# One visit for all four key tiles: grouping the products with V in a fused six-layer transformer kernel

## The chip, the cores and the metric

One NeuronCore of a Trainium2 chip runs one program. The metric is device time in microseconds (us), as the median of several executions. The engines are named as the profile names them: PE is TensorE, DVE is VectorE, ACT is ScalarE, POOL is GpSimd, and SP is SyncE, which here issues nearly all transfers. PEld is PE's loading of weights.

## The reference

The input x is 8 sequences of 512 tokens with 128 features in float32. Eight residual layers follow, four of them attention with 16 heads of 8 features:

```python
x = x + rope_attention(ln(x))       # "rope":  all keys
x = x + rwkv_ffn(ln(x))
x = x + bits_attention(ln(x))       # "bits":  tanh scores + bit biases, causal
x = x + rwkv_ffn(ln(x))
x = x + flat_attention(ln(x))       # "flat":  heads cut across the flattened (8, 512, 128)
x = x + moe(ln(x))                  # shared expert and 8 routed ones
x = x + alibi_attention(ln(x))      # "alibi": causal, linear bias
x = x + moe(ln(x))
# each attention:
attn = softmax(q @ k.T + bias)      # float32
out  = attn @ v                     # "products with V"
```

## The kernel before, in words

Attention is cut into 32 runs, one for a kind of attention and a sequence: rope for sequences 0 to 3, then bits, then flat for the same four; rope, bits and flat for sequences 4 to 7; then alibi for all eight. A run has four groups `G` of four heads, so there are 128 groups.

The order of work on each engine is written out by hand. Every engine walks the same list of ticks, 16 ticks to a group, and issues at each tick what is due there. Nothing is reordered at run time: an engine that waits holds all that stands behind it in its own list.

For one group of rope, flat or alibi the steps are these. `max_tile` (line 1144) multiplies queries with keys on PE into one of `RB = 4` banks of `ps_max`; `reduce_max` (line 2020, the instruction at line 2024) reads that bank on DVE for the row maxima. `max_rows` and `take_max_rows` turn the maxima around, and SP writes them as two more rows into the stack of queries. 28 ticks (`LAG`) after the first step, `scores` (line 1188) multiplies keys with queries again, now with the maxima taken off, into one of `SB = 3` banks of `ps_st`, and `from_scores` (line 1381, the instruction at line 1390) takes the exponential on ACT into one of `P_RING` tiles `probs`. Rope and flat have 16 such units in a group, one at each tick, four for each of the four tiles of 128 keys. Bits and alibi are causal and have 11. Bits has no maxima: its bias is made by `bias_tile` and added on DVE (line 2047).

`times_v` (line 1220, the matmul at line 1234) is the product with V. For a tile of 128 keys it issues four matmuls, one for each head, side by side in the four column quarters of the array; the profile counts two records for each, because the operands are float32. They add into the one bank `ps_o`. The function takes `visit(G)` key tiles in a row: one in bits, and `PV_KT` in the other kinds. After each key tile it raises `pv_done` by one. The table `pv_at` (lines 383 to 387) says when a visit is due: a visit that ends at key tile `last` comes `PV_LAG - 3` ticks after the last unit of that tile, and the one that ends at the last tile comes at tick `16 G + 12 + PV_LAG`, that is `16 G + 22`. With `PV_KT = 2` the first visit of a rope or flat group is due at `16 G + 14` and the second at `16 G + 22`; in alibi they are due at `16 G + 17` and `16 G + 22`. Four steps of DVE (`outputs`, line 2051) start one tick after the second visit: a transposition of `ps_o` (line 2059), a reciprocal, and the scaling. Before its first product a visit waits until that transposition of the group before has read the bank.

Three buffers hold the loop together. A unit `e` writes `probs[e % P_RING]`, and ACT waits at line 1388 until `pv_done` shows that the unit `P_RING` places earlier has been used. `q_ring` and `k_ring` hold the stacks of queries and keys of `RING` groups; SP loads the stack of group `G` (`load_stacks`, line 831, transfers at lines 850 to 860) when it is written to memory and when the scores of group `G - RING` are done, at tick `16 (G - RING) + 17 + LAG`, which is `16 G - 35` with five stacks. The first matmul that reads it is at tick `16 G`. And `ps_max` is also the bank of everything else.

Everything else is layer norms, projections, feed-forward layers, the routed experts. They are chains of steps (named "side" in the code) spread over the ticks, on all engines, and a PE step among them that needs ACT, DVE or POOL first makes PE wait in place.

Of the kernel before, what the change touches and what calls it, by code (L numbers as in the profile page):

```python
# [42 lines left out]
BIAS_AT, BIAS_LAG, EXP_LAG = 1, 2, 4  # L43
PV_LAG = 10
POST_LAG = 2 + PV_LAG
RING = 5
HQ_RING = 4
V_RING = 4
XN_DVE, XN_AT = 3, 5
P_RING = 18  # L50
PV_KT = 2
RB, SB = 4, 3
LAST_GATE = 11
BIAS_ROWS = 3 + 2 * E * HID // D
# [31 lines left out]
class Alloc:  # L86
# [5 lines left out]
    def sb(self, name, shape, dt=F32):  # L92
        return self.ctx.enter_context(self.nc.sbuf_tensor(self.tag + name, shape, dt))
# [4 lines left out]
    def sem(self, name):  # L98
        s = self.ctx.enter_context(self.nc.semaphore(self.tag + name))
        self.sems.append(s)  # L100
        return s
# [40 lines left out]
def setup(nc, d, w, al):  # L142
# [44 lines left out]

    w.q_ring = sb("q_ring", [P, RING, GH * T], BF16)
    w.k_ring = sb("k_ring", [P, RING, GH * T], BF16)
    w.vx = sb("vx", [P, V_RING, TT, H, HD + 1])  # L190
# [18 lines left out]
    w.scatter_idx = sb("scatter_idx", [P, 2, 2, MT], U32)  # L209
    w.probs = sb("probs", [P, P_RING, T])  # L210
    w.rest_loads = rest
# [91 lines left out]
def layers(nc, d, w, x_in, mids, shareds, outs, tag):  # L303
# [4 lines left out]
    def kind_of(G):  # L308
        return runs[groups[G][0]][0]
# [17 lines left out]
    def units(G):  # L327

        if causal(kind_of(G)):
            return ([(kt, [j]) for kt in range(2) for j in range(GH)] + [(2, [0, 1]), (2, [2, 3])]  # L330
                    + [(3, [0, 1, 2, 3])])
        return [(kt, [j]) for kt in range(TT) for j in range(GH)]
# [4 lines left out]
    def queries(G, kt):  # L337
        return T - (P * kt if causal(kind_of(G)) else 0)
# [40 lines left out]
    def visit(G):  # L379

        return 1 if kind_of(G) == "bits" else PV_KT

# [36 lines left out]
    def chain_end(s, n):  # L419
        first, pace = windows[s, n]  # L420
        return int(first + pace * chain_steps(n)) + 1
# [69 lines left out]
    for G, (r, g) in enumerate(groups):  # L491
        kind, s, a = runs[r]
        written = chain_end(s, PRODUCER[a])
        load_at.setdefault(max(written, 16 * (G - RING) + 17 + LAG, 0), []).append(G)
        if kind == "bits":
            bias_load_at.setdefault(max(written, 16 * (G - HQ_RING) + 17 + LAG), []).append(G)

    def loads_of(G):

        return {"flat": 2 * NPART, "alibi": 3 + NPART}.get(kind_of(G), 1 + NPART)  # L500

    def loaded(G):

        return 16 * sum(loads_of(g) for g in range(G % RING, G + 1, RING))

    with ExitStack() as ctx:
# [65 lines left out]
        max_row = [sb(f"max_row{i}", [2 * GH, T], BF16) for i in range(2)]  # L572
        probs = [w.probs[:, i, :] for i in range(P_RING)]
        o_t = sb("o_t", [P, QB, 32])
# [73 lines left out]

        stack_in = [sem(f"stack_in{i}") for i in range(RING)]
        hq_in = [sem(f"hq_in{i}") for i in range(HQ_RING)]  # L650
# [36 lines left out]
        def stack_of(ring, G, rows):  # L687

            view = ring[0:rows, G % RING, :]
            if kind_of(G) == "flat":  # L690
# [44 lines left out]
        with nc.Block() as block:  # L735
# [185 lines left out]
            def _(pe):  # L921
# [298 lines left out]
                def times_v(G, kt):  # L1220
# [8 lines left out]
                    for k in range(kt, kt + visit(G)):  # L1229
                        n_q = queries(G, k)  # L1230
                        for j in range(GH):
# [3 lines left out]
                                                    vx[:, r % V_RING, k, GH * g + j, :],  # L1235
                                                    probs[unit_no[G, i] % P_RING][:, at:at + n_q],
                                                    start=(k == 0), stop=(k == TT - 1))
# [23 lines left out]
            def _(act):  # L1261
# [119 lines left out]
                def from_scores(G, i, function):  # L1381

                    e, (kt, heads) = unit_no[G, i], units(G)[i]
                    n = queries(G, kt) * len(heads)
                    if e >= P_RING:

                        G_, i_ = all_units[e - P_RING]
                        act.wait_ge(pv_done, TT * G_ + units(G_)[i_][0] + 1)
                    act.wait_ge(st_ps, e + 1)
                    return nc.scalar.activation(probs[e % P_RING][:, 0:n], ps_st[:, e % SB, 0:n], function)  # L1390

# [840 lines left out]
```

## Time and profile before

| | |
|---|---|
| device time, median of 3 (range) | 2097.39 us (2094.68 to 2101.88) |
| the profiled execution | 2109.92 us, span 2108.1 us |
| PE busy | 1804.4 us, 86% of the span |
| DVE busy | 1623.5 us, 77% |
| ACT busy | 1227.0 us, 58% |
| POOL busy | 587.3 us, 28% |
| granted TensorE clock, mean | 0.935 of full speed |

A row of instructions gives the line of code, engine, operation, tile written and tile read, how many, the busy time and the mean of one in ns, and after the bar the engine's idle time just before them, with what ended it. A timeline row gives the start and the duration in us, and in brackets the idle time before it with what ended it. Matmuls overlap in the pipe, so a row's duration is longer than the distance to the next start; distances between starts are what they cost.

### The profile page before, as it was taken

Reading aid. Unit: us, or ns where it says so; the run is one execution under the profiler, and the core shown is the slowest. Engines: PE = TensorE matmul, PEld = TensorE weight load, DVE = VectorE, ACT = ScalarE, POOL = GpSimd, SP = SyncE. Lnnn points to the kernel's source line nnn. Section 1 sums busy time; section 2 is a strip of 40 time slices with the busy share of each in tenths; the row PEclk is TensorE's granted clock in tenths of the full one; section 3 lists DMA queues with packets and bytes.
Section 4 is the critical chain, followed back from the end, with each engine's and each line's share of the span. In section 5 each row is a group of like instructions: output and inputs, shape, how many; then the busy total and the mean of one; then the engine's idle time right before and its main releaser. Section 6 shows DMA issues by size and latency. Waiting matters only on the chain.

```text
span 2108.1 us, 43562 instructions
## 1 busy us (share of the span) xinstructions
PE 1804.4 (86%) x15933; PEld 796.5 (38%) x15933; DVE 1623.5 (77%) x3795; ACT 1227.0 (58%) x2413; POOL 587.3 (28%) x709
## 2 busy tenths in 40 slices
PE   3998988998998889887888898998888889988884
PEld 1332324443333332232333443333334545555542
DVE  7998857888888888787766878887876767777763
ACT  0566668996665455454557997665554535554450
POOL 2332333332221122233333342222212322223203
PEclk7999999998999899999999999999999989998995
DMA  4212133342122112111133432122121312221101
GB/s 132 65 59 63 51 93 105 105 127 59 51 56 65 55 56 70 57 47 51 51 86 105 113 100 70 52 67 65 56 73 57 89 40 90 88 89 60 58 24 19
DMA packets 127800, 148.73 MB, mean 71 GB/s; under 512 B 43213, under 2 KB 104321, under 8 KB 127585
## 3 DMA queue, kind: packets, MB, share of 16 engines
q1 hardware_dynamic: 124798, 143.79, 23.2%
q0 software_dynamic: 768, 1.31, 0.4%
q8 instruction: 127, 2.08, 0.4%
q10 hardware_dynamic: 2020, 0.83, 0.2%
q14 instruction: 87, 0.70, 0.1%
HBM read 101.65 MB, written 43.71 MB: 69 GB/s over the span
## 4 chain that ended last, share of the span: by engine, by line
PE 46%; DVE 29%; ACT 10%; issue 8%; POOL 4%; DMA 2%; ACTq 0%; SPq 0%; POOLq 0%; DVEq 0%
DVE n_neg_max L2024 13%; PE n_ps_o L1234 12%; PE n_ps_st L710 5%; PE n_ps_max L710 5%; ACT w_probs L1390 4%; PE n_ps_max L966 4%; PE n_ps_max L707 3%; ACT w_probs L1405 2%; PE n_ps_st L707 2%; DVE n_o_t L2059 2%; DVE n_stats L1622 2%; PE n_ps_max L1020 1%; DVE w_probs L2047 1%; PE n_ps_max L956 1%; ACT n_xnT L1277 1%
## 5 line engine op out<-in xcount | busy, mean ns | idle before, releaser
L1390 ACT ACTIVATE w_probs<-n_ps_st 128x512 f32<-128x512 f32 (+1 forms) x1728 | 958.2, 589 | 738.0 <-PE n_ps_st L710 288.4
L2024 DVE TENSOR_REDUCE n_neg_max<-n_ps_max 128x1 f32<-128x512 f32 x1376 | 880.8, 664 | 272.5 <-PE n_ps_max L1156 98.9
L710 PE MATMUL n_ps_st<-w_q_ring,w_k_ring 98*128 98x512 bf16 (+7 forms) x1536 | 471.8, 338 | 8.7 <-ACT w_probs L1390 7.6
L1234 PE MATMUL n_ps_o<-w_probs,w_vx 128*9 128x512 f32 (+3 forms) x4096 | 449.1, 547 | 6.6 <-DVE n_o_t L2059 3.5
L710 PE MATMUL n_ps_max<-w_k_ring,w_q_ring 96*128 96x512 bf16 (+3 forms) x1024 | 345.2, 355 | 46.1 <-DVE n_neg_max L2024 22.2
L2047 DVE SCALAR_TENSOR_TENSOR w_probs<-w_probs,w_alpha,n_ps_max 128x512 f32<-128x512 f32 (+1 forms) x352 | 237.3, 685 | 79.1 <-ACT w_probs L1390 52.6
L1447 POOL TENSOR_TENSOR n_ve<-n_mv,w_eps 128x4 f32<-128x4 f32 x80 | 15.9, 199 | 826.0 <-DVE n_mv L1627 678.1
L707 PE MATMUL n_ps_max<-w_k_ring,w_q_ring 96*32 96x512 bf16 x2048 | 217.3, 402 | 27.8 <-DVE n_neg_max L2024 12.2
L1405 ACT ACTIVATE w_probs<-w_probs 128x512 f32<-128x512 f32 (+1 forms) x352 | 219.1, 622 | 5.3 <-DVE w_probs L2047 4.4
L707 PE MATMUL n_ps_st<-w_q_ring,w_k_ring 98*32 98x512 bf16 x2048 | 213.2, 398 | 0.0
L710 PEld LDWEIGHTS n_ps_st<-w_q_ring,w_k_ring 98*128 98x128 bf16 (+1 forms) x1536 | 147.2, 101 | 147.6 <-ACT w_probs L1390 51.0
L710 PEld LDWEIGHTS n_ps_max<-w_k_ring,w_q_ring 96*128 96x128 bf16 x1024 | 101.6, 100 | 241.2 <-DVE n_neg_max L2024 91.4
L1234 PEld LDWEIGHTS n_ps_o<-w_probs,w_vx 128*9 128x9 f32 x4096 | 88.9, 93 | 222.5 <-issue 166.0
L1182 PE MATMUL n_ps_max<-n_hq_ring,n_hk_stack 117*128 117x256 bf16 (+3 forms) x512 | 141.7, 309 | 3.1 <-ACT n_xnT L1277 0.9
L707 PEld LDWEIGHTS n_ps_max<-w_k_ring,w_q_ring 96*32 96x32 bf16 x2048 | 60.1, 98 | 142.1 <-DVE n_neg_max L2024 59.4
L2059 DVE STREAM_TRANSPOSE n_o_t<-n_ps_o 128x512 f32<-128x512 f32 x128 | 90.3, 705 | 26.6 <-PE n_ps_o L1234 26.4
L1216 PE MATMUL n_ps_st<-w_mask_kq,w_ident_bf 128*128 128x128 bf16 x512 | 103.1, 226 | 0.0
L1462 POOL CAST n_k_parts<-n_k 128x512 bf16<-128x512 f32 (+1 forms) x40 | 24.4, 609 | 280.7 <-ACT n_k L1317 122.4
L1184 PE MATMUL n_ps_max<-w_mask_kq,w_ident_bf 128*128 128x128 bf16 x512 | 101.9, 224 | 0.0
L1156 PE MATMUL n_ps_max<-w_mask_qk,w_ident_bf 128*128 128x128 bf16 x512 | 101.2, 223 | 0.0
L956 PE MATMUL n_ps_max<-w_ident,n_xn 128*128 128x128 f32 x256 | 43.7, 295 | 50.5 <-DVE n_xn L1633 50.2
L1449 POOL TENSOR_TENSOR n_rstd<-n_ve,w_neg_half 128x4 f32<-128x4 f32 x80 | 82.0, 1025 | 6.3
(289 smaller groups left out, 2145.7 us busy)
## 6 DMA issues: line engine op xcount, KB each, us to landing
w_q_ring<-q_scratch SPq DMA_DIRECT2D x384, 96.0 KB
w_k_ring<-k_scratch SPq DMA_DIRECT2D x96, 288.0 KB
n_hq_ring<-u_scratch SPq DMA_DIRECT2D x96, 156.0 KB
k_scratch<-n_k_parts SPq DMA_DIRECT2D x32, 384.0 KB, 3.6
q_scratch<-n_q_parts SPq DMA_DIRECT2D x32, 384.0 KB, 3.2
w_k_ring<-k_scratch SPq DMA_DIRECT2D x96, 96.0 KB
u_scratch<-n_k_parts SPq DMA_DIRECT2D x8, 288.0 KB
u_scratch<-n_k_parts SPq DMA_DIRECT2D x24, 96.0 KB
```

The costliest lines, as they stand in the source:

```text
L707: last = nc.tensor.matmul(out[32 * u:32 * u + 32], stack[:, 4 * t + u, 32 * j:32 * j + 32], moving, start=True, stop=stop)
L710: return nc.tensor.matmul(out, stack[:, j, P * t:P * t + P], moving, start=True, stop=stop)
L1156: last = nc.tensor.matmul(out[:, keys - P:keys], w.ident_bf[:], w.mask_qk[:], start=False, stop=True)
L1182: nc.tensor.matmul(out[:, n_q * m:n_q * m + n_q], hk_stack[:, n % 2, q0:q0 + P], hq_ring[:, G % HQ_RING, T * j + q0:T * j + T], start=True ...
L1184: last = nc.tensor.matmul(out[:, n_q * m:n_q * m + P], w.ident_bf[:], w.mask_kq[:], start=False, stop=True)
L1216: last = nc.tensor.matmul(out[:, n_q * m:n_q * m + P], w.ident_bf[:], w.mask_kq[:], start=False, stop=True)
L1234: last = nc.tensor.matmul(ps_o[32 * j:32 * j + HD + 1, T - n_q:T], vx[:, r % V_RING, k, GH * g + j, :], probs[unit_no[G, i] % P_RING][:, a ...
L1390: return nc.scalar.activation(probs[e % P_RING][:, 0:n], ps_st[:, e % SB, 0:n], function)
L1405: nc.scalar.activation(probs[e % P_RING][:, 0:n], probs[e % P_RING][:, 0:n], ACT.Exp).then_inc(exp_done, 1)
L2024: v.tensor_reduce(neg_max[:, n % 2, qt, heads[0]:heads[-1] + 1], ps_max[:, r % RB, 0:keys * len(heads)].rearrange("p (j k) -> p j k", k=keys),
L2047: v.scalar_tensor_tensor(out=probs[e % P_RING][:, 0:n], in0=probs[e % P_RING][:, 0:n], scalar=w.alpha[:, 0:1], in1=ps_max[:, r % RB, 0:n], ...
L2059: v.transpose(o_t[:].rearrange("p b e -> p (b e)"), ps_o[:]).then_inc(o_read, 1)
```

## The change

Three constants change. The four key tiles of a group are taken by one call of `times_v`, with 16 matmuls in a row (32 records), in rope, flat and alibi; the due time of that call is the one of the former second visit, tick `16 G + 22`. Bits keeps its visits of one tile. The ring of probability tiles grows from 18 to 22, and the rings of stacks shrink from five groups to four, so the load of a stack is due at tick `16 G - 19`. The four extra tiles take 8 KB of a partition, and the two rings give 8 KB back.

```diff
-RING = 5
+RING = 4
 HQ_RING = 4
 V_RING = 4
 XN_DVE, XN_AT = 3, 5
-P_RING = 18
-PV_KT = 2
+P_RING = 22
+PV_KT = 4
```

## Rows read from the trace of the kernel before

**Rows 1.** The page: busy time by engine, and the granted clock in 40 slices.

```profile
PE 1804.4 (86%) x15933; PEld 796.5 (38%) x15933; DVE 1623.5 (77%) x3795; ACT 1227.0 (58%) x2413; POOL 587.3 (28%) x709
...
PEclk7999999998999899999999999999999989998995
```

**Rows 2.** The page: the chain that ended last, shares of the span by engine.

```profile
PE 46%; DVE 29%; ACT 10%; issue 8%; POOL 4%; DMA 2%; ACTq 0%; SPq 0%; POOLq 0%; DVEq 0%
```

**Rows 3.** The page: the costliest groups of instructions, with idle time and releaser.

```profile
L1390 ACT ACTIVATE w_probs<-n_ps_st 128x512 f32<-128x512 f32 (+1 forms) x1728 | 958.2, 589 | 738.0 <-PE n_ps_st L710 288.4
L2024 DVE TENSOR_REDUCE n_neg_max<-n_ps_max 128x1 f32<-128x512 f32 x1376 | 880.8, 664 | 272.5 <-PE n_ps_max L1156 98.9
```

**Rows 4.** PE's timeline in rope, around a first visit (start, duration, instruction).

```profile
216.85 0.39 PE L710 MATMUL n_ps_max<-w_k_ring,w_q_ring 96*128 96x512 bf16 x1
217.07 0.38 PE L710 MATMUL n_ps_st<-w_q_ring,w_k_ring 98*128 98x512 bf16 x1
217.38 1.91 PE L1234 MATMUL n_ps_o<-w_probs,w_vx 128*9 128x512 f32 x16
219.22 0.38 PE L1043 MATMUL n_ps_max<-w_w_r,n_mid 128*128 128x128 f32 x1
```

**Rows 5.** PE's timeline in flat: a visit between matmuls in column quarters.

```profile
1353.20 1.89 PE L1234 MATMUL n_ps_o<-w_probs,w_vx 128*9 128x512 f32 x16
1354.92 0.39 PE L707 MATMUL n_ps_max<-w_k_ring,w_q_ring 96*32 96x512 bf16 x4
```

**Rows 6.** PE's timeline in alibi: two visits of a group, and the last group's.

```profile
1803.24 1.69 PE L1234 MATMUL n_ps_o<-w_probs,w_vx 128*9 128x512 f32 x16
1804.86 0.39 PE L710 MATMUL n_ps_max<-w_k_ring,w_q_ring 96*128 96x512 bf16 x1
...
1807.16 0.84 PE L1234 MATMUL n_ps_o<-w_probs,w_vx 128*9 128x256 f32 x16
1807.93 0.34 PE L710 MATMUL n_ps_st<-w_q_ring,w_k_ring 98*128 98x384 bf16 x1
...
2047.80 2.34 PE L1234 MATMUL n_ps_o<-w_probs,w_vx 128*9 128x512 f32 x32
2050.07 0.39 PE L1008 MATMUL n_ps_max<-w_bias,w_ones 3*128 3x512 bf16 x1
```

**Rows 7.** DVE's timeline, a rope run, 203 to 270 us: idle at the visits.

```profile
205.82 0.69 DVE L2024 TENSOR_REDUCE n_neg_max<-n_ps_max 128x1 f32<-128x512 f32 x1 [2.23 <-PE n_ps_max L710]
...
220.63 1.89 DVE L2024 TENSOR_REDUCE n_neg_max<-n_ps_max 128x1 f32<-128x512 f32 x3 [1.45 <-PE n_ps_max L710]
...
247.82 0.69 DVE L2024 TENSOR_REDUCE n_neg_max<-n_ps_max 128x1 f32<-128x512 f32 x1 [2.52 <-PE n_ps_max L710]
...
255.87 2.48 DVE L2024 TENSOR_REDUCE n_neg_max<-n_ps_max 128x1 f32<-128x512 f32 x4 [1.52 <-PE n_ps_max L710]
...
262.81 0.67 DVE L2024 TENSOR_REDUCE n_neg_max<-n_ps_max 128x1 f32<-128x512 f32 x1
```

**Rows 8.** PE's timeline, after the last second visit of the same rope run.

```profile
260.91 0.39 PE L710 MATMUL n_ps_max<-w_k_ring,w_q_ring 96*128 96x512 bf16 x1
```

**Rows 9.** DVE's timeline, a flat run, 1338 to 1398 us: idle at the visits.

```profile
1342.41 0.69 DVE L2024 TENSOR_REDUCE n_neg_max<-n_ps_max 128x1 f32<-128x512 f32 x1 [0.71 <-PE n_ps_max L707]
...
1363.45 0.69 DVE L2024 TENSOR_REDUCE n_neg_max<-n_ps_max 128x1 f32<-128x512 f32 x1 [1.30 <-PE n_ps_max L707]
...
1378.41 0.69 DVE L2024 TENSOR_REDUCE n_neg_max<-n_ps_max 128x1 f32<-128x512 f32 x1 [0.58 <-PE n_ps_max L707]
...
1387.26 3.08 DVE L2024 TENSOR_REDUCE n_neg_max<-n_ps_max 128x1 f32<-128x512 f32 x5 [1.30 <-PE n_ps_max L707]
```

**Rows 10.** SP's timeline: a stack's load, and PE's first matmul on it.

```profile
32.00 0.88 SPq L855 DMA_DIRECT2D w_k_ring<-k_scratch  x1
...
38.04 1.89 PE L710 MATMUL n_ps_max<-w_k_ring,w_q_ring 96*128 96x512 bf16 x4 [5.51 <-DMA w_q_ring<-q_scratch]
```

**Rows 11.** PE's timeline in flat: a visit at the lower clock.

```profile
774.28 3.59 PE L1234 MATMUL n_ps_o<-w_probs,w_vx 128*9 128x512 f32 x16
```

## The prediction

> **What bounds the kernel now.** I read the page's engine shares first. PE is busy for 86% of the span, DVE for 77%, ACT for 58% [rows 1]. No engine is full, so the next view is the chain that ended last: PE carries 46% of it and DVE 29% [rows 2]. The chain hops between the two. The groups of instructions say why: DVE's reductions of maxima were preceded by 272.5 us of idle time, ended by PE's matmuls, while ACT's exponentials were preceded by 738.0 us [rows 3]. ACT has room and follows PE. PE and DVE starve each other in turn, because only four banks lie between them. The timelines show where: each time PE makes a visit to V it produces no maxima for 1.8 us, and DVE often runs dry just then, for 1.45 us at 220.63 or 1.52 us at 255.87 [rows 7].
>
> This gives an exact way to count. DVE's own work does not change, so any change of the span is the change of DVE's total idle time. It is enough to say at which visits DVE idles less and at which more.
>
> **What the change does on PE.** In rope two ordinary matmuls start 0.22 us apart (216.85, 217.07), but a visit starts 0.31 us after the matmul ahead of it, and from its start to the next matmul pass 1.84 us [rows 4]. In flat, where the neighbours work in column quarters too, a visit costs 1.72 us from start to next start [rows 5]. So the two key tiles themselves cost 1.72 us, and going into and out of the quarters costs 0.09 + 0.12 = about 0.2 us, in rope and, with the same full-width neighbours, in alibi. Alibi has a direct check: the two visits of a group cost 1.62 and 0.77 us, together 2.39, while in the last group all four tiles already follow one another and cost 2.27 [rows 6]; with the entry saved that is 0.2 us again. The change takes one entry and exit from each of 32 rope and 32 alibi groups: 64 x 0.2 = 13 us less work for PE. Flat gains nothing here.
>
> The rows thus show an extra cost on both sides of a visit only where the width changes. The Trainium skill, TensorEngine Tiling (Array Packing), Tiling Modes, states the cause: changing the tiling mode drains the engine. By that rule alone the whole change would be worth those 13 us, the second case below.
>
> **What it does to DVE.** The merged visit is one block of 1.84 + 1.72 = 3.56 us in rope, 3.44 in flat and about 2.3 in alibi. DVE can bridge at most four banks, at some 0.6 us for one (1.89 us for three at 220.63 [rows 7]) about 2.4 us, plus side work. So the rope and flat block is longer than what the banks can hold, even when all are full; the two shorter visits were not. The former first visit disappears, and with it the idle time that DVE had there, at most 1.84 us; the former second visit becomes 1.72 us longer (1.50 in alibi, 2.27 - 0.77), and DVE idles for what it has no tiles for.
>
> A rope run, 203 to 270 us [rows 7]. First visits at 202.9, 217.4, 234.8 and 253.6 end in idle times of 2.23, 1.45, none and 1.52 us: 5.2 us saved. The second visit at 244.7 leaves DVE dry for 2.52 us already, the one at 227.6 for less: 1.72 us more each. At 259.1 the next maximum is finished at 260.91 + 0.39 = 261.30 [rows 8] and DVE comes to it at 262.81, so 1.5 us are in hand and 0.2 us are added. At 210.0 DVE does not idle either; between 0.2 and 1.72 us I take the middle, 1.0. Together 4.6 us: the run gains 0.6 us.
>
> A flat run, 1338 to 1398 us [rows 9]. The first of its four first visits leaves 0.71 us and the last 1.30, the two between 0.3 together: 2.3 saved. Second visits at 1361.3 and 1376.2 are already followed by idle time (1.30, 0.58): 1.72 more each. The other two, without idle time, get 1.0 each, bounds as before. Together 5.4: the run loses 3.1 us, bounds 1.5 and 4.6.
>
> I counted all merged groups so along the two timelines, each second visit with its own reserve as at 259.1: 93 pairs of visits, which is all of rope and flat and 29 of 32 in alibi (the row that groups these reductions is L2024's [rows 3]). Idle saved against idle added: rope 32.1 against 39.8, flat 31.7 against 44.5, alibi 27.3 against 28.7. That is 7.7 + 12.8 + 1.5 (scaled to 32) = **22 us lost**.
>
> The count leaves out that PE has 13 us less to do and, where the first visit fell on a busy DVE, stands ahead afterwards as far as the banks allow. I credit the 13 us whole and no more: where a first visit covers the time of a side step that PE must wait for, PE without it only comes earlier and waits longer. So 22 - 13 = **9 us more**.
>
> **The other parts.** *The wait of ACT.* With 22 tiles, unit 6 of a group takes the place of a unit of the group before that the first key tile of the merged visit still reads, and both are due at the same tick. ACT thus waits at line 1388 for the first quarter of the visit, about 0.86 us (half of 1.72). Behind it in ACT's list stand the next exponentials and ACT's side steps of that tick. PE needs none of them before its block is over, 2.6 us later, and ACT is idle for 42% of the span [rows 1]: I take zero. If that cover were gone, at most 64 x 0.86 = 55 us; nothing in the rows points there. In alibi 22 tiles are two whole groups, so nothing waits.
>
> *The stacks.* A load is due at `16 G - 19` instead of `16 G - 35`. A run of 64 ticks lasts 65.9 us (visits at 202.9 and 268.8), so a tick is 1.03 us and 19 ticks are 19.6 us. The first load was issued at 32.00 and its data let PE start at 38.04 [rows 10]: 6 us, issue of four transfers included. 13 us remain. SP's list keeps its order otherwise; its wait for the scores sits one tick behind PE as before, and behind it stand the same writes of maxima and side transfers. Zero, with a bound of 0 to 6 us.
>
> *DVE's output steps* come behind the visit in DVE's list, due at the same tick as before; their wait is part of the idle time counted above. The last group's visits were adjacent already [rows 6], so the end of the program does not change.
>
> **The clock.** The granted clock is below 9 tenths in six slices [rows 1], and a visit at the lower level, 1.2 instead of 2.4 GHz, lasts 3.59 us, not 1.89 [rows 5, 11]: 1.7 us more. Longer waits between blocks could bring more such stretches, denser blocks fewer; I put it at zero, with ten such visits (17 us) to either side. The Trainium skill, TensorE: Matmul & The Clock Gate, Part 1, says that the gate falls back to half rate when PE has idled; by it the waits that lose their cover would push towards the fourth case.
>
> **The rivals and the chances.** The profiled execution took 2109.92 us, span 2108.1 and 1.8 around it, 0.6% over the median of 2097.39. I apply differences to the median. A measurement of this kernel can tell about 0.3%, 6.3 us, from no change.
>
> 1. *Forecast, 0.33:* DVE starves at the long block, PE's savings pay part: +9, **2106 us**, its own range 2097 to 2116.
> 2. *PE sets the pace, 0.23:* side work fills DVE's gaps, and the 13 us come through: 2084 us. For it: PE holds the larger part of the chain. Against it: DVE's 272.5 us of idle time are already there at visits half as long.
> 3. *Nothing to be seen, 0.25:* the two accounts cancel, 2097 us; it would also be the result if the merged visits fell where DVE has reserves, as at 259.1.
> 4. *Slower by more, 0.19:* the 22 us come in full and ten more visits' worth falls to the lower clock: 22 + 17 = +39, 2136 us. It decides as soon as PE's first wait after a block is longer than the visit that used to cover it.
>
> That the visits are not merged at all has no chance: `pv_at` then has one entry for a group.
>
> The third case and about a sixth of the forecast's lie within 0.3% (up to 2103.7). Faster 0.23, same 0.30, slower 0.47. The range goes from a little under the second case to a little under the fourth: 2081 to 2134.
>
> **What would show it.** In the profile after: 32 records to a visit and 96 visits fewer; in rope 3.56 us from a visit's start to the next matmul, and 13 us less of PE's chain on entries and exits. If I am right, the idle time before DVE's reductions grows from 272.5 us by 10 to 25, and every rope and flat visit is followed by an idle row. If it falls, PE set the pace. A wait on transfers of stacks ahead of `max_tile`, other than at the start, would show the fourth stack missed; idle ACT rows released by line 1234 that PE then waits for would show the probability ring too small. A mean clock below 0.925 would put the loss on the clock.

## The result, and the profile after

| kernel | median of runs | profiled execution | span | mean clock | PE / DVE / ACT busy |
|---|---|---|---|---|---|
| before | 2099.64 us | 2109.92 us | 2108.1 us | 0.935 | 86 / 77 / 58% |
| after | 2192.68 us | 2176.59 us | 2174.8 us | 0.919 | 84 / 75 / 57% |

The change makes the kernel slower: ratio 1.0417, 95% interval 1.0318 to 1.0515. The forecast was 2106 us with a range up to 2134, so the sign of the likeliest case was right and its size was not: +93 us where +9 was forecast, and beyond the slowest case too. The profiled execution is the fastest of four after the change, so the two profiles differ by 66.7 us only.

The page of the kernel after, lines that answer to [rows 1 to 3] (busy time by engine, granted clock in 40 slices, the chain by engine, and the groups with busy time, mean ns and the idle time before them):

```profile
PE 1835.3 (84%) x15933; PEld 818.5 (38%) x15933; DVE 1627.8 (75%) x3795; ACT 1230.0 (57%) x2413; POOL 586.9 (27%) x709
...
PEclk7999999999999899899989999988989889999995
...
PE 48%; DVE 26%; ACT 9%; issue 8%; POOL 4%; DMA 3%; ACTq 0%; SPq 0%; POOLq 0%; DVEq 0%
...
L1390 ACT ACTIVATE w_probs<-n_ps_st 128x512 f32<-128x512 f32 (+1 forms) x1728 | 963.2, 589 | 799.9 <-PE n_ps_st L710 274.6
L2024 DVE TENSOR_REDUCE n_neg_max<-n_ps_max 128x1 f32<-128x512 f32 x1376 | 880.8, 665 | 288.8 <-PE n_ps_max L710 117.5
...
L2059 DVE STREAM_TRANSPOSE n_o_t<-n_ps_o 128x512 f32<-128x512 f32 x128 | 90.7, 708 | 64.7 <-PE n_ps_o L1234 64.7
```

L2059 in the kernel before:

```profile
L2059 DVE STREAM_TRANSPOSE n_o_t<-n_ps_o 128x512 f32<-128x512 f32 x128 | 90.3, 705 | 26.6 <-PE n_ps_o L1234 26.4
```

Three things are to be seen. PE carries more of the chain and DVE less. L2024's idle time grew from 272.5 to 288.8 us, by 16.3, inside the 10 to 25 that the prediction named as a sign that it is right, though the loss is ten times the forecast; L2059, DVE's transpose of a group's outputs, had 26.6 us before and has 64.7 now. And more slices of the clock line are below 9: ten after, six before.

PE's timeline of the kernel after: a merged visit in rope, one in flat and one in alibi, each with the matmul that follows (start, duration, instruction):

```profile
240.90 3.62 PE L1234 MATMUL n_ps_o<-w_probs,w_vx 128*9 128x512 f32 x32
244.45 0.39 PE L710 MATMUL n_ps_max<-w_k_ring,w_q_ring 96*128 96x512 bf16 x1
...
1385.34 3.61 PE L1234 MATMUL n_ps_o<-w_probs,w_vx 128*9 128x512 f32 x32
1388.78 0.39 PE L707 MATMUL n_ps_max<-w_k_ring,w_q_ring 96*32 96x512 bf16 x4
...
1866.80 2.34 PE L1234 MATMUL n_ps_o<-w_probs,w_vx 128*9 128x512 f32 x32
1869.08 0.34 PE L710 MATMUL n_ps_st<-w_q_ring,w_k_ring 98*128 98x384 bf16 x1
```

A block lasts 3.55, 3.44 and 2.28 us from start to next start; 3.56, 3.44 and about 2.3 were forecast from [rows 4 to 6]. So the blocks have the length that was foreseen; what was not foreseen lies elsewhere.

PE's timeline further on in the same rope run shows where (in brackets the wait before, and what ended it). First the kernel before, around a first visit:

```profile
234.30 0.39 PE L710 MATMUL n_ps_max<-w_k_ring,w_q_ring 96*128 96x512 bf16 x1 [0.19 <-DVE n_neg_max L2024]
234.52 0.38 PE L710 MATMUL n_ps_st<-w_q_ring,w_k_ring 98*128 98x512 bf16 x1
234.83 1.90 PE L1234 MATMUL n_ps_o<-w_probs,w_vx 128*9 128x512 f32 x16
236.67 0.39 PE L710 MATMUL n_ps_max<-w_k_ring,w_q_ring 96*128 96x512 bf16 x1
236.90 0.38 PE L710 MATMUL n_ps_st<-w_q_ring,w_k_ring 98*128 98x512 bf16 x1
237.12 0.60 PE L956 MATMUL n_ps_max<-w_ident,n_xn 128*128 128x128 f32 x4
237.55 0.38 PE L710 MATMUL n_ps_max<-w_k_ring,w_q_ring 96*128 96x512 bf16 x1
...
239.38 1.13 PE L966 MATMUL n_ps_max<-n_xnT,w_b_wT 128*128 128x512 f32 x2 [0.79 <-ACT n_xnT L1277]
```

Then the kernel after, the same steps:

```profile
249.36 0.39 PE L710 MATMUL n_ps_max<-w_k_ring,w_q_ring 96*128 96x512 bf16 x1 [0.19 <-DVE n_neg_max L2024]
249.59 0.38 PE L710 MATMUL n_ps_st<-w_q_ring,w_k_ring 98*128 98x512 bf16 x1
249.96 0.39 PE L710 MATMUL n_ps_max<-w_k_ring,w_q_ring 96*128 96x512 bf16 x1
250.19 0.38 PE L710 MATMUL n_ps_st<-w_q_ring,w_k_ring 98*128 98x512 bf16 x1
251.92 1.12 PE L956 MATMUL n_ps_max<-w_ident,n_xn 128*128 128x128 f32 x4 [1.35 <-DVE n_xn L1633]
252.83 0.63 PE L710 MATMUL n_ps_max<-w_k_ring,w_q_ring 96*128 96x512 bf16 x1
...
255.12 2.08 PE L966 MATMUL n_ps_max<-n_xnT,w_b_wT 128*128 128x512 f32 x2 [0.37 <-ACT n_xnT L1277]
256.99 0.63 PE L710 MATMUL n_ps_max<-w_k_ring,w_q_ring 96*128 96x512 bf16 x1
```

The first visit stood between the pairs of matmuls that are now at 249.36 and 249.96. Before, L956 starts two matmuls behind the visit without a wait, 2.82 us after the start of the first pair. Now it starts 2.56 us after it. Leaving out 1.84 us of work brings it forward by 0.26 us only; for the rest PE waits, 1.35 us, for DVE's normalised rows. Within this wait the granted clock falls, and until 261.25 it is at its lower level, 1.2 GHz (0.50 of full speed from 251.90 to 261.25): an ordinary matmul takes 0.63 us instead of 0.38, and L966 2.08 instead of 1.13.

This is not one place alone. In 95 groups the first visit stood by itself. From the matmul behind that place to the end of the second visit, summed over the 95, PE's list ran at the lower clock for 47 us before and 218 us after, by the granted clock of the two traces, and PE's waits there grew from 69 to 128 us. From the second visit to the next group's first place the time at the lower clock went down, from 117 to 41 us. A single wait does not decide: PE has 92 waits of 1 us or more at the full clock before and 91 after, and in 26 and 34 of them the clock falls during the wait or within 1.5 us behind it.

DVE's timeline over the same microseconds:

```profile
244.88 0.69 DVE L2024 TENSOR_REDUCE n_neg_max<-n_ps_max 128x1 f32<-128x512 f32 x1 [2.08 <-PE n_ps_max L710]
245.49 0.70 DVE L2059 STREAM_TRANSPOSE n_o_t<-n_ps_o 128x512 f32<-128x512 f32 x1
...
257.66 0.69 DVE L2024 TENSOR_REDUCE n_neg_max<-n_ps_max 128x1 f32<-128x512 f32 x1 [2.08 <-PE n_ps_max L710]
...
261.07 0.69 DVE L2024 TENSOR_REDUCE n_neg_max<-n_ps_max 128x1 f32<-128x512 f32 x1 [1.66 <-PE n_ps_max L710]
```

At 244.88 it idles for the merged visit, 1.72 us more than the 0.36 us before the same reduction in the kernel before (229.81), just what the prediction adds. At 257.66 and 261.07 there is no visit at all: DVE idles for PE's slow side steps, 2.08 and 1.66 us where the kernel before has 0.97 (240.76) and 0.41 (242.67).

The view of waits of the kernel after holds two that were absent or small before (engine, line, what it waited for: us in total, times, longest; the second had 26.4 us in 9 waits):

```profile
ACT w_probs L1390 <- PE n_ps_o L1234: 71.7, 61, 3.5
...
DVE n_o_t L2059 <- PE n_ps_o L1234: 64.7, 32, 11.7
```

### The profile page after: what moved, and what is told of

Its sections match the earlier page's. It is cut to its first block, busy times and chain, and to the rows that moved or that the text cites. A ratio compares the mean times of both kernels' runs of the same rounds, so it can differ in the third digit from the quotient of the medians.

```text
span 2174.8 us, 43558 instructions
## 1 busy us (share of the span) xinstructions
PE 1835.3 (84%) x15933; PEld 818.5 (38%) x15933; DVE 1627.8 (75%) x3795; ACT 1230.0 (57%) x2413; POOL 586.9 (27%) x709
## 3 DMA queue, kind: packets, MB, share of 16 engines
q8 instruction: 127, 2.08, 0.4%
## 4 chain that ended last, share of the span: by engine, by line
PE 48%; DVE 26%; ACT 9%; issue 8%; POOL 4%; DMA 3%; ACTq 0%; SPq 0%; POOLq 0%; DVEq 0%
PE n_ps_o L1234 14%; DVE n_neg_max L2024 11%; PE n_ps_st L710 5%; PE n_ps_max L710 5%; ACT w_probs L1390 4%; PE n_ps_max L966 4%; PE n_ps_max L707 3%; PE n_ps_st L707 3%; ACT w_probs L1405 2%; DVE n_o_t L2059 2%; DVE n_stats L1622 2%; PE n_ps_max L956 1%; DVE w_probs L2047 1%; PE n_ps_max L1020 1%; PE n_ps_max L1182 1%
## 5 line engine op out<-in xcount | busy, mean ns | idle before, releaser
L1390 ACT ACTIVATE w_probs<-n_ps_st 128x512 f32<-128x512 f32 (+1 forms) x1728 | 963.2, 589 | 799.9 <-PE n_ps_st L710 274.6
L2024 DVE TENSOR_REDUCE n_neg_max<-n_ps_max 128x1 f32<-128x512 f32 x1376 | 880.8, 665 | 288.8 <-PE n_ps_max L710 117.5
L710 PE MATMUL n_ps_st<-w_q_ring,w_k_ring 98*128 98x512 bf16 (+7 forms) x1536 | 477.9, 341 | 10.3 <-ACT w_probs L1390 8.4
L1234 PE MATMUL n_ps_o<-w_probs,w_vx 128*9 128x512 f32 (+3 forms) x4096 | 422.5, 538 | 5.4 <-DVE n_o_t L2059 2.3
L710 PE MATMUL n_ps_max<-w_k_ring,w_q_ring 96*128 96x512 bf16 (+3 forms) x1024 | 353.9, 363 | 57.3 <-DVE n_neg_max L2024 32.9
L707 PE MATMUL n_ps_max<-w_k_ring,w_q_ring 96*32 96x512 bf16 x2048 | 224.5, 414 | 29.7 <-DVE n_neg_max L2024 13.2
L707 PE MATMUL n_ps_st<-w_q_ring,w_k_ring 98*32 98x512 bf16 x2048 | 220.5, 410 | 0.0
L1234 PEld LDWEIGHTS n_ps_o<-w_probs,w_vx 128*9 128x9 f32 x4096 | 94.9, 93 | 249.9 <-issue 212.5
L2059 DVE STREAM_TRANSPOSE n_o_t<-n_ps_o 128x512 f32<-128x512 f32 x128 | 90.7, 708 | 64.7 <-PE n_ps_o L1234 64.7
L956 PE MATMUL n_ps_max<-w_ident,n_xn 128*128 128x128 f32 x256 | 45.3, 304 | 56.9 <-DVE n_xn L1633 56.7
L707 PEld LDWEIGHTS n_ps_st<-w_q_ring,w_k_ring 98*32 98x32 bf16 x2048 | 62.0, 100 | 58.6 <-issue 27.0
```

Source lines behind the costliest of these rows:

```text
L707: last = nc.tensor.matmul(out[32 * u:32 * u + 32], stack[:, 4 * t + u, 32 * j:32 * j + 32], moving, start=True, stop=stop)
L710: return nc.tensor.matmul(out, stack[:, j, P * t:P * t + P], moving, start=True, stop=stop)
L1234: last = nc.tensor.matmul(ps_o[32 * j:32 * j + HD + 1, T - n_q:T], vx[:, r % V_RING, k, GH * g + j, :], probs[unit_no[G, i] % P_RING][:, a ...
L2024: v.tensor_reduce(neg_max[:, n % 2, qt, heads[0]:heads[-1] + 1], ps_max[:, r % RB, 0:keys * len(heads)].rearrange("p (j k) -> p j k", k=keys),
L2059: v.transpose(o_t[:].rearrange("p b e -> p (b e)"), ps_o[:]).then_inc(o_read, 1)
```

## The experiments

Three theories stood against each other. **A, cover and clock:** the first visit filled a stretch in which PE otherwise waits; without it the clock falls more often, and everything on PE takes twice as long there. **B, the late due tick:** ACT's and DVE's new waits above hold up their queues. **C, the long block:** 3.5 us without maxima starve DVE, whatever the clock does. The rings come as a fourth candidate. The diffs below are against the kernel after, but for those of e1_rings, e6_ones and e7_ones_flat, which are against the kernel before.

The clock has two levels, 1.2 and 2.4 GHz. A mean of 0.919 thus means that 2 x (1 - 0.919) of the span, 353 us, ran at the lower one. This half-clock time, from the span and mean clock of each execution, stands in the table as a mean over the executions of each kernel. The ratio is to the kernel before on the same chip.

| kernel | median us | ratio (95%) | mean clock | half-clock us |
|---|---|---|---|---|
| before | 2099.6 | 1 | 0.939 | 255 |
| after | 2192.7 | 1.0417 (1.0318 to 1.0515) | 0.912 | 385 |
| e1_rings | 2100.4 | 1.0004 (0.9978 to 1.0030) | 0.940 | 252 |
| e2_early | 2265.1 | 1.0783 (1.0735 to 1.0832) | 0.878 | 551 |
| e3_split | 2156.9 | 1.0272 (1.0230 to 1.0314) | 0.913 | 374 |
| e4_alibi | 2125.7 | 1.0108 (1.0048 to 1.0168) | 0.929 | 300 |
| e5_cover | 2215.7 | 1.0530 (1.0453 to 1.0607) | 0.950 | 221 |
| e6_ones | 2060.2 | 0.9793 (0.9721 to 0.9865) | 0.949 | 209 |
| e7_ones_flat | 2092.8 | 0.9953 (0.9915 to 0.9991) | 0.939 | 257 |
| e8_early_out | 2268.8 | 1.0778 (1.0697 to 1.0858) | 0.875 | 566 |
| e9_cover1 | 2174.8 | 1.0331 (1.0286 to 1.0377) | 0.941 | 257 |
| e10_out_late | 2228.2 | 1.0589 (1.0552 to 1.0626) | 0.897 | 459 |
| e11_at20 | 2211.8 | 1.0491 (1.0462 to 1.0520) | 0.905 | 422 |

**What a microsecond of half-clock time costs** can be read without any edit. The 31 executions of the kernel before that the ratios use go from a span of 2081.7 us at 0.949 (212 us of half-clock time) to 2110.2 at 0.932 (287 us): 28.5 us for 75; a line through all of them has 0.37 us per us. If PE never waited it would be 0.5, as instructions take twice as long. I use 0.37 to 0.5. This is an estimate: an execution with more waits may have more time at the lower clock for that reason, and the line cannot part the two. The Trainium skill, TensorE: Matmul & The Clock Gate, Part 1, charges half of the throttled time. The executions of the kernel before lie somewhat below that; PE also waits at the lower clock (0.37 us at 255.12 above), which would lower the price.

### e1_rings: the rings alone

```diff
-RING = 5
+RING = 4
-P_RING = 18
+P_RING = 22
```

> The kernel before with 22 probability tiles and stacks of 4 groups; the visits stay at two key tiles each. The time of the kernel before is 2099.6 us and that of the change 2192.7. If the rings play no part (the prediction's reading), it stays within 6 us of the kernel before. If the shorter ring of stacks makes PE or SP wait, or if 4 more tiles change the order in which ACT and PE wait, a good part of the 93 us shows here: 2130 us or more.

Measured 2100.4 us, ratio 1.0004 (0.9978 to 1.0030). The rings cost nothing that can be told, so the loss comes from the visits.

### e2_early, e11_at20, e8_early_out, e10_out_late: the new waits taken away

e2_early, in `pv_at` (e11_at20 has 20 in place of 18):

```diff
-            pv_at[unit_tick(G, last_of[G, last]) + PV_LAG - 3 if last < TT - 1 else 16 * G + 12 + PV_LAG] = (G, kt)
+            pv_at[unit_tick(G, last_of[G, last]) + PV_LAG - 3 if last < TT - 1 else 16 * G + (18 if visit(G) == TT else 12 + PV_LAG)] = (G, kt)
```

e10_out_late, in `out_at` (e8_early_out has -3 in place of 3, on top of e2_early):

```diff
-    out_at = {16 * G + 4 * (TT - 1) + PV_LAG + 1 + i: (G, i) for G in range(NG) for i in range(4)}
+    out_at = {16 * G + 4 * (TT - 1) + PV_LAG + (3 if visit(G) == TT else 1) + i: (G, i) for G in range(NG) for i in range(4)}
```

> The changed kernel with the merged visit of a group due at tick 16 G + 18 instead of 16 G + 22; the outputs stay where they are. The key tile that ACT waits for at line 1388 is then read 4 ticks before ACT needs its place. Theory B (ACT's 71.7 us of waits at L1390 for PE's visit and DVE's 64.7 us at L2059 hold up the two queues): both waits shrink to under 20 us and the time falls below 2140 us. Theory A (the work that covered the waits where the first visit stood is gone, so PE idles and the clock falls) and theory C (the block of 3.6 us starves DVE): the waits at L1390 vanish too, but the time stays above 2165 us, as the block is as long as before and one place is still empty.

> The change with the merged visit two ticks earlier, at 16 G + 20, between the change (22: 2193 us) and e2_early (18: 2265 us); the outputs stay at 23. ACT's waits for key tile 0 (71.7 us) should be gone. If they carried part of the loss: 2183 us or less. If the place of the visit in the order decides, as between 22 and 18: 2215 to 2245 us, with more half-clock time than the change's 385 us.

> The kernel e2_early with the outputs moved along: the merged visit at tick 16 G + 18, DVE's transpose, reciprocal and product at 16 G + 19 to 21 instead of 23 to 25. e2_early took 2265 us, 72 more than the change, though ACT waited no longer: DVE idled 412 us before its maxima against 289. If DVE lost there the work of its own that follows the visit at 16 G + 22 (outputs of about 2 us) and covers the block, the idle time falls back below 330 us and the time to 2180 to 2210 us. If the place of the visit among the scores decides, it stays at 2250 to 2270.

> The change with DVE's outputs two ticks later (16 G + 25 to 28), so that DVE does not come to the transpose while the visit still runs; the visits are unmoved. Theory B: L2059's idle time falls from 64.7 us to 35 or less, and of the 38 us that it grew at least half comes off the time: 2165 to 2178 us. If those waits only take the place of idle time before the next maximum: 2188 to 2198, and L2024's idle time grows by what L2059's loses.

In e2_early ACT's wait for the visit is gone and L2059's is at 24.2 us, and yet the time is 72 us more than with the change. e11_at20 lies between: the waits are gone (26.1 us at L2059), 2211.8 us. In e10_out_late L2059's idle time falls as meant, and L2024's takes its place:

```profile
L2024 DVE TENSOR_REDUCE n_neg_max<-n_ps_max 128x1 f32<-128x512 f32 x1376 | 884.1, 666 | 352.3 <-PE n_ps_max L710 130.3
...
L2059 DVE STREAM_TRANSPOSE n_o_t<-n_ps_o 128x512 f32<-128x512 f32 x128 | 90.4, 706 | 35.7 <-PE n_ps_o L1234 35.7
```

That is 29.0 us less at L2059 and 63.5 more at L2024 than after the change; ACT's wait is as before, 73.2 us. e8_early_out was a guess of mine at why tick 18 is so bad (DVE's outputs no longer follow the block); they were moved along, and the time stayed, 2268.8 us, so that guess falls. It also brings L2059's wait back, from 24.2 to 70.2 us, at no cost that can be told.

Moving a visit or the outputs moves the clock too, so the clock has to be taken off before B is judged. Against the change, e2_early has 166 us more of half-clock time, worth 61 to 83, and 75 us more of span; e11_at20 37, worth 14 to 18, and 21; e10_out_late 73, worth 27 to 37, and 37. Each time the loss is about what the clock costs, and nothing of the removed waits comes back. Theory B falls by this, as far as the price of the clock holds. In all four the half-clock time rises with the time. Why the lower clock is reached more often from ticks 18 and 20 than from 22 stays open.

### e3_split: short blocks, first place still empty

```diff
-        return 1 if kind_of(G) == "bits" else PV_KT
+        return 1 if kind_of(G) == "bits" else 2
+            early = 16 * G + 9 + PV_LAG if visit(G) == 2 else unit_tick(G, last_of[G, last]) + PV_LAG - 3
-            pv_at[unit_tick(G, last_of[G, last]) + PV_LAG - 3 if last < TT - 1 else 16 * G + 12 + PV_LAG] = (G, kt)
+            pv_at[early if last < TT - 1 else 16 * G + 12 + PV_LAG] = (G, kt)
```

> The changed kernel with the visit cut in two again, two key tiles each, but both late: at ticks 16 G + 19 and 16 G + 22 (the kernel before has them at 16 G + 14 and 16 G + 22 in rope and flat). No block is longer than in the kernel before, and key tile 0 is read early enough for ACT. Theory C (length of the block): back to 2095 to 2115 us. Theory B: the same, as ACT no longer waits. Theory A (the place where the first visit stood needs its cover): the place is still empty, so at least a third of the loss stays: 2130 to 2170 us.

Measured 2156.9 us, as A said. The visits are those of the kernel before in number and length; only the first of each pair stands later, beside the second (five ticks in rope and flat). Half-clock time is 374 us, nearly that of the change. The added 119 us cost 44 to 60 us; the loss in span is 56, and no block is longer than before. So the clock explains this part of the loss, without block length.

The other part is the step from e3_split to the change, 33 us of span at only 11 us more of half-clock time, worth 4 to 6. Some 28 us thus belong to what the long block adds and not to the clock. DVE's wait at its transposition is 31.0 us in e3_split and 64.7 after the change; but e8_early_out and e10_out_late say that sparing this wait alone gains nothing. Theory C, the length of the block, fits this part. No run isolates it.

### e5_cover and e9_cover1: long blocks, first place filled with throwaway work

`cover` waits as `times_v` does and makes the first products of `times_v` without counting `pv_done`. In e5_cover:

```diff
+    cover_at = {unit_tick(G, last_of[G, 1]) + PV_LAG - 3: G for G in range(NG) if visit(G) == TT}
...
+                def cover(G):
...
+                    for k in range(2):
...
+                            nc.tensor.matmul(ps_o[32 * j:32 * j + HD + 1, T - n_q:T],
+                                             vx[:, r % V_RING, k, GH * g + j, :],
+                                             probs[unit_no[G, i] % P_RING][:, at:at + n_q],
+                                             start=(k == 0), stop=(k == 1))
...
+                    if t in cover_at:
+                        cover(cover_at[t])
```

e9_cover1 has `range(1)` and stops each product at once.

> The changed kernel with the products of key tiles 0 and 1 made once more, as throwaway work, at the tick where the first visit used to stand; the merged visit then makes all four from the start. PE gets 32 x 1.84 + 32 x 1.72 + 32 x 1.62 = 166 us of extra work. Theory A (without a visit there PE waits, uncovered, and the clock falls): the granted clock comes back to 0.93 or more, half-clock time falls from 353 us to 300 or less, and in spite of the 166 us the time does not rise above the changed kernel's 2193 us by more than 1%: 2150 to 2215. Theory C (the long block alone starves DVE, the clock is incidental): the block stays, and DVE also idles again at the first place (91 us by the prediction's count of idle time saved there): about 2284 us, clock near 0.91.

> As e5_cover, but only the products of key tile 0 are made as throwaway work at the tick of the former first visit: about 96 x 0.9 = 87 us more for PE than in the change. e5_cover (166 us more) took 2215.7 us at 221 us of half-clock time, the change 2192.7 at 385 (means of their executions). In the executions of the kernel before, a microsecond of half-clock time costs 0.36 us of span. If the clock is a cause of its own, half-clock time falls to 300 or less, which gives back 30 us or more; blocks of 0.9 us at that place take less from DVE than the 91 us of e5_cover, 10 to 40: the time comes to 2165 to 2200 us, no more than the change's in spite of 87 us more work. If the clock is only a by-product of the waits, 2193 + 45 = 2238 us.

e5_cover: mean clock 0.950, above the kernel before, and 2215.7 us, 1.05% over the change with 166 us more of PE work (just past the 2215 that A allowed, far from the 2284 of C). The clock came back with the long block in place, which C did not allow. From change to e5_cover half-clock time fell by 164 us, worth 61 to 82; the span grew by 24. Filling the place thus cost an estimated 85 to 106 us beside the clock. The prediction had counted 91 us of idle time saved there, which fits, but the profile does not show it: L2024's idle time is 339.1 us, 50 above that of the change.

e9_cover1 is the plainest of all: with an estimated 87 us of useless work **added** (its rows hold 107.5 us of busy time), the kernel takes 2174.8 us. That is 18 less than the change by the medians, but the intervals of the two ratios overlap, so the runs show that it is no slower, and not that it is faster. If the clock were only a by-product, 2238 us were expected. PE's busy time grew by 41 us only, from 1835.3 to 1876.4, so the rest of PE's work takes some 60 us less than after the change. The same stretch of PE's timeline as above, in e9_cover1 (L1254 is the throwaway work; L956 stands at L957 here, L1633 at L1654):

```profile
245.37 0.39 PE L711 MATMUL n_ps_max<-w_k_ring,w_q_ring 96*128 96x512 bf16 x1 [0.19 <-DVE n_neg_max L2045]
245.59 0.38 PE L711 MATMUL n_ps_st<-w_q_ring,w_k_ring 98*128 98x512 bf16 x1
245.91 1.05 PE L1254 MATMUL n_ps_o<-w_probs,w_vx 128*9 128x512 f32 x8
...
247.93 0.66 PE L957 MATMUL n_ps_max<-w_ident,n_xn 128*128 128x128 f32 x4 [0.44 <-DVE n_xn L1654]
248.42 0.38 PE L711 MATMUL n_ps_max<-w_k_ring,w_q_ring 96*128 96x512 bf16 x1
...
250.25 1.13 PE L967 MATMUL n_ps_max<-n_xnT,w_b_wT 128*128 128x512 f32 x2 [0.79 <-ACT n_xnT L1298]
```

The wait is 0.44 us instead of 1.35, the clock stays up, and the side step takes 1.13 us instead of 2.08.

Four kernels make a square of block length and first place: short and filled (before) 255 us at the lower clock, short and empty (e3) 374, long and empty (after) 385, long and filled (e5) 221. The half-clock time follows the place, not the length of the block. In the traces, the stretch from the first place to the second visit has 47, 202, 218 and 42 us of it, in this order, and e9_cover1 has 113.

### e4_alibi: the change in alibi alone

```diff
-        return 1 if kind_of(G) == "bits" else PV_KT
+        return {"bits": 1, "alibi": 4}.get(kind_of(G), 2)
```

> The change in alibi alone: rope and flat visit V twice per group, at the ticks of the kernel before; the rings are those of the change. The runs of alibi took 8 us more in the changed kernel's profile, against 30 us in rope and 33 in flat. If the loss arises where the block is made (A and C), it is 2102 to 2114 us. If it comes from the rings, or from one place that upsets everything after it, it is 2130 us or more. By the count of the prediction alone (28.7 us of idle time added, 27.3 saved, 6 us of entries and exits saved) it would be about 5 us faster than before, 2095.

2125.7 us. It lies between the two answers foreseen: 23 us of span, of which 45 us more at the lower clock are 17 to 22. Without the clock 1 to 6 us are left. Why alibi alone costs 23 us here, and took only 8 us more in the changed kernel's profile, stays open.

### e6_ones and e7_ones_flat: shorter visits, more of them

Both on the kernel before; e6_ones:

```diff
-PV_KT = 2
+PV_KT = 1
```

e7_ones_flat:

```diff
-        return 1 if kind_of(G) == "bits" else PV_KT
+        return 1 if kind_of(G) in ("bits", "flat") else PV_KT
```

> The kernel before with one key tile per visit in rope, flat and alibi too: four visits in a group, in rope and flat at ticks 16 G + 10, 14, 18, 22. By the step on entries and exits it costs PE 0.2 us for each of two more visits in 32 rope and 32 alibi groups, 13 us. Theory A: visits every four ticks dilute PE's waits: half-clock time falls from 276 us (249 in e1_rings) to 220 or less, worth 15 to 30 us. Theory C: blocks of 0.9 us starve DVE less: L2024's idle time falls from 272.5 to 240 or less. Both together: 2065 to 2095 us. If entries and exits decide: 2110 to 2120.

> The kernel before with one key tile per visit in flat alone, where an entry and an exit cost nothing extra by the rows, as the neighbours work in column quarters too. If shorter and denser visits help by themselves, 8 to 20 us faster than before (2080 to 2092); if nothing hangs on the visits' length below 1.8 us, 2100.

If empty stretches and long blocks cost, the opposite of the change should pay, and it does: four visits of one key tile take 2060.2 us, ratio 0.9793, the fastest kernel of all and faster than before and after. The page of e6_ones:

```profile
PE 1788.6 (87%) x15933; PEld 775.3 (38%) x15933; DVE 1622.9 (79%) x3795; ACT 1235.8 (60%) x2413; POOL 586.7 (29%) x709
...
PEclk7999999999998989999999999999999999998995
...
L2024 DVE TENSOR_REDUCE n_neg_max<-n_ps_max 128x1 f32<-128x512 f32 x1376 | 882.8, 665 | 236.7 <-PE n_ps_max L1156 96.4
```

L2024's idle time is 36 us lower than in [rows 3], and half-clock time 46 us lower, worth 17 to 23 of the 42 us in span. So 19 to 25 us are gained beside the clock. In flat alone the gain is 0.5%, at the lower edge of what was expected, and the half-clock time is not lower than before (257 us), so this little is not the clock's. Whether a visit's shortness or its even spacing does more was not separated.

## Why the prediction was wrong, and where it was right

In means of the executions the span grew from 2099.9 to 2189.1 us, by 89. The 130 us more at the lower clock (255 to 385) take 48 to 65 of it; 24 to 41 remain.

- **The step that failed first: "I put it at zero, with ten such visits (17 us) to either side."** The clock cost 48 to 65 us by the estimate above. The sum priced the lower clock by visits, as if only they ran slower; in the timeline after, the side steps and the maxima behind the empty place are what takes longer, and there are 95 such places. e3_split shows the clock loss without long blocks, e5_cover and e9_cover1 its return. The Trainium skill, TensorE: Matmul & The Clock Gate, Part 1, says that the gate falls to half rate when PE has idled. That pushed the right way, and the trace agrees in direction: a 1.35 us wait, then matmuls at 0.63 us. The prediction gave it a place in the fourth case only.
- **"I credit the 13 us whole": mis-sized.** The count of idle time gave 22 us lost; 24 to 41 remain beside the clock, and some 28 by e3_split. If the count was right, none of the 13 us came back. The count fits what remains and what e5_cover cost, but no run shows it by itself. The reason given for not crediting more ("where a first visit covers the time of a side step that PE must wait for, PE without it only comes earlier and waits longer") is just what happened; it should have been carried on to the clock.
- **The fourth case** had the mechanism, with +39 for the 89 of span, and its 2136 us lay just outside the stated range. Its condition was wrong: it should decide "as soon as PE's first wait after a block is longer than the visit that used to cover it". The wait at 251.92 is 1.35 us, shorter than the 1.84 us of the visit, and the clock fell all the same.
- **PE's blocks:** 32 records each, 3.55, 3.44 and 2.28 us, as forecast. The saved entries are there; in e6_ones the added ones did not keep it from being faster.
- **ACT's wait, taken as zero:** it appears (61 times, 1.2 us each, against 0.86 forecast), and PE's waits for L1390 grew only from 7.6 to 8.4 us. e2_early and e11_at20 remove it and gain nothing beyond what the clock takes. Right, as far as these runs tell.
- **DVE's outputs, "part of the idle time counted above":** L2059 took 38 us more, which I had not named as a place; in e10_out_late idle time appears at L2024 when L2059 is spared, and in e8_early_out L2059's return costs nothing. Right that it is no cost of its own.
- **The stacks and the ring, zero:** right by e1_rings. PE waits for a stack once, at the start, 7.0 us (5.5 before).
- **The signs to look for:** "a mean clock below 0.925 would put the loss on the clock" was the one that pointed at the cause: 0.919 in the profile.

## What to carry to other kernels

Before work is gathered into fewer, longer visits, look at what the engine would do in the places that become empty: there the work was cover for waits, and with it the clock stayed up, so that moving work can cost time though no work is added. Read the mean granted clock beside every comparison and price it over everything in the slow stretch, not over the moved piece alone. When a merge loses, try the opposite: here twice as many visits of half the length, spread evenly, took 2% less than the kernel before.

## What was not expected of the hardware

- Useless work did not make the kernel slower: with an estimated 87 us of throwaway products added on PE (e9_cover1) it took 2174.8 us against 2192.7, a difference within the noise, as the half-clock time fell from 385 to 257 us.
- Among kernels with the same or nearly the same work for PE the time rises with the half-clock time: 2060 us at 209, 2100 at 255, 2126 at 300, 2157 at 374, 2193 at 385, 2212 at 422, 2228 at 459, 2265 at 551. It is not the clock alone: the step from 374 to 385 is too large for it.
- Moving the same visit by two ticks of about a microsecond each changes the granted clock: 0.912 at tick 22, 0.905 at 20, 0.878 at 18. The runs do not tell why. Nor do they tell whether a visit keeps the clock up by its own work or only by covering the wait that would follow.
